# A graph kernel whose last pass gathers twelve source blocks by lists instead of multiplying count matrices, and whose weight columns are copied three or four at a time

**Profile.** The page is one execution under the profiler, slowest core; times in us unless marked ns, Lnnn a source line. Parts: engine busy times, 40 slices in busy tenths (PEclk is TensorE's granted clock), DMA queues, the critical chain, the costliest instruction groups (busy, mean ns, idle before and its releaser), DMA issues.

```text
span 3260.8 us, 58764 instructions
## 1 busy us (share of the span) xinstructions
PE 3066.2 (94%) x18902; PEld 2508.3 (77%) x18902; DVE 2280.0 (70%) x8978; ACT 1777.1 (54%) x4799; POOL 1966.5 (60%) x1956
## 2 busy tenths in 40 slices
PE   6888999999998998799999998999999998999998
PEld 5766777777777776578888886788888877888887
DVE  6868989989998999367777776566666673323333
ACT  3667878878788777444444444344444453232322
POOL 6737777777777777477777777677777770000000
PEclk9999999999999999899999999999999999999999
DMA  6347877877887878767777776776767766444443
GB/s 202 110 163 225 258 236 246 256 242 247 252 251 243 254 250 282 230 196 212 215 215 217 214 218 187 257 214 209 216 208 214 216 194 227 160 151 140 148 171 120
DMA packets 338323, 690.01 MB, mean 212 GB/s; under 512 B 61814, under 2 KB 185532, under 8 KB 337114
## 3 DMA queue, kind: packets, MB, share of 16 engines
q1 hardware_dynamic: 244506, 433.77, 39.7%
q0 software_dynamic: 91568, 250.58, 27.2%
q10 hardware_dynamic: 1936, 1.84, 0.2%
HBM read 495.15 MB, written 190.82 MB: 210 GB/s over the span
## 4 chain that ended last, share of the span: by engine, by line
PE 72%; DVE 10%; DMA 9%; ACT 3%; POOL 3%; issue 2%; SPq 0%; ACTq 0%; DVEq 0%
PE PS L2164 24%; PE PS L2252 15%; PE PS L2210 7%; PE PS L2212 6%; DMA G<-T,idx 5%; PE PS L2118 4%; PE PS L1964 3%; PE PS L1965 2%; PE PS L2091 2%; POOL G L2323 2%; PE PS L2142 2%; DVE soh L1530 2%; PE PS L2178 1%; DVE M L1413 1%; DMA AW<-awp 1%
## 5 line engine op out<-in xcount | busy, mean ns | idle before, releaser
L2323 POOL DMA_INDIRECT G<-T,idx x1800 | 1840.5, 1022 | 640.0 <-issue 254.3
L2164 PE MATMUL PS<-H,aw 128*128 128x256 f32 x4214 | 1077.3, 382 | 14.1 <-DMA aw<-AW 9.3
L2164 PEld LDWEIGHTS PS<-H,aw 128*128 128x128 f32 x4214 | 789.0, 191 | 130.5 <-issue 10.0
L1782 ACT ACTIVATE R<-G,wD 128x256 fp32r<-128x256 f32 x990 | 501.0, 508 | 691.3 <-PE PS L2212 517.9
L1422 DVE SCALAR_TENSOR_TENSOR R<-G,wD,R 128x256 fp32r<-128x256 f32 x990 | 479.6, 484 | 372.1 <-ACT R L1782 368.6
L2212 PE MATMUL PS<-R,Mr 128*128 128x512 f32 x990 | 573.6, 581 | 24.2 <-DVE R L1422 22.6
L2210 PE MATMUL PS<-G,M 128*128 128x257 f32 x1620 | 517.1, 402 | 38.3 <-DMA G<-T,idx 34.8
L2252 PE MATMUL PS<-HH,cr 128*128 128x512 f32 x2205 | 501.5, 389 | 0.3 <-DVE cr L1611 0.2
L2252 PEld LDWEIGHTS PS<-HH,cr 128*128 128x128 f32 x2205 | 413.3, 188 | 88.4 <-DVE cr L1611 2.6
L1840 ACT CAST atp<-PS 128x512 bf16<-128x512 f32 x588 | 335.3, 574 | 125.6 <-PE PS L2091 95.3
L2210 PEld LDWEIGHTS PS<-G,M 128*128 128x128 f32 x1620 | 264.1, 192 | 74.7 <-DMA G<-T,idx 28.1
(11 more groups left out here) (268 smaller groups left out, 3960.8 us busy)
## 6 DMA issues: line engine op xcount, KB each, us to landing
aw<-AW SPq DMA_DIRECT2D x301, 448.0 KB
AT<-atp SPq DMA_DIRECT2D x539, 128.0 KB
br<-AT SPq DMA_DIRECT2D x77, 896.0 KB, 4.9
AW<-awp SPq DMA_DIRECT2D x264, 256.0 KB
G<-T,idx POOLq DMA_INDIRECT x1800
AT<-atf SPq DMA_DIRECT2D x49, 256.0 KB
T<-tst SPq DMA_DIRECT2D x96, 128.0 KB
H<-T SPq DMA_DIRECT2D x12, 896.0 KB, 8.0
```

Source lines behind the costliest of these rows:

```text
L1782: e.activation(R[m % NR][:, 0:D], G[slot][:, 0:D], ACT.Copy, scale=wD[:, k // NC, k % NC:k % NC + 1]).then_inc(s_rw, 1)
L2164: ins = e.matmul(ps, aw[n_ % NAW][:, s_ % 7, :], H[:, s_, :], start=s_ == 0, stop=s_ == NBK - 1)
L2323: e.indirect_dma_start(G[slot][:, 0:D], None, TAB[p][0:N, :], bass.IndirectOffsetOnAxis(ap=idx[:, block_of(p, k), k % NC:k % NC + 1], axis ...
```

**Starting point.**

| | us |
|---|---|
| median of 3 runs | 3260.97 (3257.08 to 3280.19) |
| profiled execution, device time | 3262.61 |
| its span | 3260.8 |
| its mean granted TensorE clock | 0.984 |

**Computes.**

```python
edge_index = jnp.stack([src, dst])
x = _layernorm(x + _L0_gnn_ref(x, edge_index, ...), axis=-1)
x = _layernorm(x + _L1_gnn_ref(x, L1_gnn_W, edge_index), axis=-1)
x = _layernorm(x + _L2_gnn_ref(x, edge_index, edge_weight, ...), axis=-1)   # two aggregations
x = _layernorm(x + _L3_gnn_ref(x, L3_gnn_W, edge_index), axis=-1)

# L3, the last pass: sums over the edges that LEAVE a node, and a loop for each node
deg = segment_sum(ones, src); deg_rsqrt = rsqrt(deg)
h = x @ W.T
msgs = (deg_rsqrt[src] * deg_rsqrt[dst])[:, None] * h[dst]
out = segment_sum(msgs, src, num_segments=N)
```

**Modification.** Six pairs of source blocks, 18 to 23 (`MERGED`), that is the twelve source blocks 36 to 47 and the groups 9, 10 and 11, are no longer built as count matrices and no longer multiplied as such in the last pass. Since the graph is symmetric, the edges that leave a source block go to the dst blocks from which as many come. When the edges of dst block b are sorted into cells, a cell of source pair m now holds the edges with sources in the lower block of the pair from slot 0 upwards, and those of the upper block from slot 127 downwards (`tops`, `OT`, `rank2`, `pick2`, `full`). For a merged pair the cells of dst blocks 2m and 2m+1 of one half are laid over each other in one list of 128 places (`merge`, 15 steps of DVE in pass 2, which fill `key4` and `idx4`). In the last pass POOL gathers 312 chunks of 128 rows of a table `TAB[4]` (which ACT's queue stores during pass 3), ACT rounds them (`rows4_`), DVE makes the one-hot and the remainder (`hot4`, `low4`), and PE multiplies them 348 times (`use4`) between the matmuls of the pieces. 63 pieces are left of 84. Three buffers of `R`, three of `Mr4` and seven of `G4` serve the lists.

In pass 1 the 257th columns are copied three or four at once (`weight_columns`), the permutations `S` have nine places instead of 18, and the weights in `pace()` are other numbers. `prefixT` and the like are set up in the first stage.

The core of the diff:

```diff
+M0, NMP = 18, 6
+MERGED = range(M0, M0 + NMP)
+MB0, MB1 = 2 * M0, 2 * (M0 + NMP)
+KEPT = [m_ for m_ in range(NSG) if 2 * m_ not in MERGED]
+NCOL, NOWN = 25, 4
+NG4, NM4, NR4 = 7, 3, 3
...
-    work = [17.3 if b >= NBW else 13.8 if b in D1 else 12.9 for b in BORDER]
+    work = [17.9 if b >= NBW else 14.4 if b in D1 else 11.5 for b in BORDER]
...
-BUILD0 = [("cellhot", 0), ("pieces",), ("pick", 0), ("pack", 0), ("over", 0), ("less", 0), ("slots", 0), ("load", 0),
+BUILD0 = [("tops",), ("cellhot", 0), ("pieces",), ("pick", 0), ("pick2", 0), ("pack", 0), ("full", 0), ("over", 0), ("less", 0), ("slots", 0), ("load", 0),
...
-    S_ += [(0, ("build", "dup", 0)), (k - 7, ("build", "totals", 0)), (k + 9, ("build", "cells", 0))]
+    S_ += [(k - 8, ("build", "dup", 0)), (k - 7, ("build", "totals", 0)), (k + 9, ("build", "cells", 0))]
...
+            if pair not in MERGED:
+                T_.append((at_ + 1, ("pair", i, j)))
+                if whole:
+                    S_.append((at_ + 2, ("keep", i, pair // 2)))
...
-        V_.append((k + 1, ("low", q)))
+        V_.append((k + 3, ("low", q)))
...
-        S = sb("S", [P, NC, P], BF16)
+        S = sb("S", [P, HC, P], BF16)
...
-        PIECES = [(g, i) for g in range(1, NSG) for i in range(PB_)]
+        PIECES = [(g, i) for g in KEPT[1:] for i in range(PB_)]
...
-        SET = [[PR, PC, PB[0], PB[1]], [PA[0], PA[1], PT, PH]]
+        SIX = [PR, PC, PB[0], PB[1], PA[0], PA[1]]
+        bank4 = lambda s_: (PT, PH)[s_ % 2] if MB0 <= s_ < MB1 else SIX[DENSE4.index(s_) % 6]
+        pitch = (PIECE0[-1] - 36) / len(USES4)
+        use_at = lambda u: 8 + u * pitch
...
+                if p == 4:
+                    w.wait_ge(s_ev, project_at(p, i) + 1)
+                    w.wait_ge(s_t4[i % 4], 16 * (i // 4))
+                    dma(TAB[4][b * P:b * P + rows_of(b), :], H4[0:rows_of(b), b, :], s_t4[i % 4])
...
-            def weight_column(k):
-
-                slot, _ = gather_of(pass_gather(1, k))
+            def weight_columns(i):
+
                 w.wait_ge(s_v, at["wn", 5])
-                w.wait_ge(s_mm, k - NG + 1)
-                b = block_of(1, k)
-                e.copy(G[slot][:, D:D + 1], wD[:, b, k % NC:k % NC + 1]).then_inc(s_wc, 1)
+                w.wait_ge(s_mm, COLUMNS[i][-1] - NG + 1)
+                for ks in runs_of(COLUMNS[i]):
+                    slot, _ = gather_of(pass_gather(1, ks[0]))
+                    b, c = block_of(1, ks[0]), ks[0] % NC
+                    ins = e.copy(Gs[:, slot:slot + len(ks), D], wD[:, b, c:c + len(ks)])
+                ins.then_inc(s_wc, 1)
...
+            def rows4_(n_):
+
+                w.wait_ge(s_g4[n_ % NG4], 16 * (n_ // NG4 + 1))
+                w.wait_ge(s_m4, LAST_USE4[n_ - NR4] + 1 if n_ >= NR4 else 0)
...
+                e.copy(R[n_ % NR4][:, 0:D], G4[:, n_ % NG4, :]).then_inc(s_rw4, 1)
...
+            def hot4(u):
+
+                n_, s_, c = USES4[u]
+                w.wait_ge(s_m4, u - NM4 + 1)
+                done(e.tensor_scalar(Mr4[u % NM4][:, :], iot4[:, :], key4[:, s_ // 2, s_ % 2, c:c + 1], None, ALU.is_equal), ("M4", u))
+
+            def low4(n_):
+
+                both = R[n_ % NR4]
+                w.wait_ge(s_rw4, n_ + 1)
+                done(e.tensor_tensor(both[:, D:2 * D], G4[:, n_ % NG4, :], both[:, 0:D].bitcast(F32), ALU.subtract), ("low4", n_))
...
+            with e.Else():
+                for i in range(4):
+                    w.wait_ge(s_t4[i], 16 * len(range(i, NBK, 4)))
+                for n_, uses in enumerate(CHUNKS4):
+                    s_, c = uses[0]
+                    if n_ >= NG4:
+                        w.wait_ge(s_v, at["low4", n_ - NG4])
+                    e.indirect_dma_start(G4[:, n_ % NG4, :], None, TAB[4][0:N, :],
+                                         bass.IndirectOffsetOnAxis(ap=idx4[:, s_ // 2, s_ % 2, c:c + 1], axis=0)).then_inc(s_g4[n_ % NG4], 16)
```

More of the change, by code:

```diff
@@ L279, with columns, runs_of @@
 PACE = pace()
+def columns():
+    slots = [(2 * NBK + k) % NG for k in range(chunks_of(1))]
+    starts = [k for k, s in enumerate(slots) if s in (0, 4) or k == 0]
+    return [range(a, b) for a, b in zip(starts, starts[1:] + [chunks_of(1)])]
+COLUMNS = columns()
+COLUMNS_AT = {ks[-1] - NG + 1: i for i, ks in enumerate(COLUMNS) if i > 1}
+def runs_of(ks):
+    return [x for x in (range(max(ks[0], a), min(ks[-1] + 1, a + NC)) for a in range(ks[0] // NC * NC, ks[-1] + 1, NC)) if len(x)]
 def spread_units():
@@ L359, in last_place, with positions_of, batches_of, merged_columns @@
     return max(j for j in range(NPOS) if pair_at(b, j) == pair)
+def positions_of(b):
+    return [j for j in range(NPOS) if b >= NBW or b in D1 or pair_at(b, j) not in MERGED]
+def batches_of(b):
+    out = []
+    for j in positions_of(b):
+        if out and len(out[-1]) < CB and out[-1][-1] == j - 1:
+            out[-1].append(j)
+        else:
+            out.append([j])
+    return out
+BATCH0 = [sum(len(batches_of(b)) for b in BORDER[:i]) for i in range(NBK + 1)]
+BATCHES = [(i, batch) for i, b in enumerate(BORDER) for batch in batches_of(b)]
+BATCH = {(BATCHES[n_][0], j): (n_, q) for n_ in range(len(BATCHES)) for q, j in enumerate(BATCHES[n_][1])}
+PAIRED = [(i, j) for i, b in enumerate(BORDER) for j in positions_of(b) if pair_at(b, j) not in MERGED]
+PAIR_COUNT = {x: n_ + 1 for n_, x in enumerate(PAIRED)}
+def merged_columns(own):
+    if own not in MERGED:
+        first = M0 + (own < M0)
+        return [(0, NMP, first)]
+    return [x for x in ((0, own - M0, M0), (own + 1 - M0, NMP, own + 2)) if x[0] < x[1]]
+def merged_chunks():
+    out = []
+    for g in range(NMP):
+        whole = [m_ for m_ in range(NCOL) if m_ != M0 + g]
+        out += [[(2 * g, m_)] for m_ in whole]
+        out += [[(2 * g, NCOL + i), (2 * g + 1, NCOL + i)] for i in range(NOWN)]
+        out[-1] += [(2 * g, SELF), (2 * g + 1, SELF)]
+        out += [[(2 * g + 1, m_)] for m_ in whole]
+    return out
+CHUNKS4 = merged_chunks()
+USES4 = [(n_, s_, c) for n_, uses in enumerate(CHUNKS4) for s_, c in uses]
+LAST_USE4 = [max(u for u, x in enumerate(USES4) if x[0] == n_) for n_ in range(len(CHUNKS4))]
+DENSE4 = [s_ for g in KEPT for s_ in range(4 * g, min(4 * g + 4, NBK))]
 def build_steps():
@@ L443, in behind @@
             out[12].append(("split",))
+            for i in range(15):
+                out[40 + 4 * i].append(("merge", i))
         if engine == 2:
             out[3].append(("bad",))
+            out[110].append(("bad4",))
         if engine != 1:
@@ L836, in program @@
         W2 = sb("Wt1", [P, 2, D])
-        G = [sb(f"G{i}", [P, D + 1]) for i in range(NG)]
+        Gs = sb("Gs", [P, NG, D + 1])
+        G = [Gs[:, i, :] for i in range(NG)]
         onehots = ExitStack()
@@ L1543, in behind_ @@
                     done(e.memset(keyS[96:128, ETAIL:EC], 8192), "pad")
+                elif kind == "merge":
+                    merge(i)
                 elif kind == "split":
@@ L2120, in behind_ @@
                     ins.then_inc(s_wg, 1)
+                elif kind == "bad4":
+                    w.wait_ge(s_v, at["bad4"])
+                    e.matmul(PC[:, 1:2], ones[:, :], bad4[:, 2:3], start=True, stop=True).then_inc(s_bad, 1)
                 elif kind == "bad":
@@ L2263, in tensor @@
                     head(n)
+                uses = list(range(len(USES4)))
                 for j in range(len(PIECES)):
-                    piece(j)
+                    piece(j, uses)
+                for u in uses:
+                    use4(u)
         def gpsimd(e):
```

409 lines of the change are left out of this document (300 added, 109 removed).

**After the run.** The kernel now needs 0.95% less time.

The changed kernel takes 3238.11 us in the median of 6 runs (3231.53 to 3245.39), the kernel before 3265.74 us in 6 (3257.08 to 3280.19). The ratio is 0.9905, with a 95% interval from 0.9886 to 0.9924. The forecast was 3223 us, with a range from 3188 to 3256. In a second series the ratio was 0.9926 (0.9901 to 0.9952), so the change is worth 0.7 to 1.0%.

The account below looks back on a forecast made before the run. PE was taken to bound the last pass and passes 2 and 3, no single engine pass 1. Terms -54.5 + 12 + 4.5 + 3 + 6 - 12 + 3 = -38 us gave 3223 us against the median, range 3188 to 3256.

Parts of the forecast that it names:

- 240 matmuls fewer: Last pass: 588 matmuls of 128x512 go and 348 come for the lists, 240 fewer at 0.2272 us, -54.5 us.
- What feeds the lists: Last pass: list roundings on ACT, remainders and one-hots on DVE come late behind casts, +12 us (0 to 35).
- POOL's side: Last pass: 312 new gathers at 1.25 us, 390 us under 446, cost nothing while 56 us of slack covers holds.
- first rival: Last pass: PE waits for gathers, ACT or DVE more than charged; pass 480 to 495 us, total 3250 us; chance 0.20.
- Pass 1: Dropped pairs, one-hots, evictions and copies against added DVE and rank steps: -12 us (-40 to +27).
- second rival: Pass 1: ACT's 170 us less work kept PE waiting before; pass 1 falls by 40, total 3195 us; chance 0.20.
- First stage: End of the first stage: `tops`, 9 us on DVE, delays `dup` and POOL's first gather, +6 us (3 to 10).
- Head: Start of the last pass, paced by transfers: seven gathers and last `TAB[4]` stores add 0.9 MB, +3 us (0 to 6).
- passes 2 and 3: 15 merge steps on DVE and 49 stores issued from ACT, while PE sets the time: +3 us (0 to 12).
- Tail: After the last matmul: another closing, root and scale, and three more normalizations, +4.5 us (3 to 6).
- rival on the other side: Last pass: rounds of R's three buffers reach 5.3 us in most rounds, 551 us, total 3315 us; chance 0.07.
- signs: Profile readings named beforehand: last-pass length, PE share and waits, gather times, first gather, pass 1 busy times, limits on stage changes.

**Why the prediction held, and where its steps did not.**

- **240 matmuls fewer, -54.5 us: right in count, a little off in price.** I let the 0.2272 us stand for the matmuls that stay. They came every 0.2315 us outside the stalls, which is 8 us of the stretch, put at nothing in the sum; its cause stays open. Waits already met cost nothing that can be read.
- **What feeds the lists, +12 us within 0 to 35: mis-sized.** This is the step that failed. The stretch is 36.6 us over the old price of its matmuls: 28.4 us of stalls for the +12, and the 8.1 of the slower pitch. I charged the excess of one round over the three buffers at 31 casts of ACT. Parting ACT's casts gave 0.9 us alone, which is nothing within the scatter, parting DVE's 10.8. A DVE cast holds the remainder, the one-hot and POOL, and with closings beside it remainders stood up to 4.4 us behind their rounding.
- **POOL's side at nothing, as long as its slack covers it: gathers were held, but are not shown to be what PE mostly waited for.** The row that I had, the gather of 2.84 us beside two long operations of DVE, showed the price, and I used it for the first rival alone. It held 24 times in the stretch, by some 1.5 us each, 36 us. At 0.27 us a chunk a hold is made good after six chunks, about half the way to the next DVE cast, and gathers landed in 3.5 us in the median. By the trace the cover mostly sufficed: PE's waits have late gathers behind them at one remove for 3.0 us, and with four buffers ACT waited 84.6 us for gathers in a stretch as long. What the held gathers cost by longer detours stays open. The Trainium skill (SBUF — State Buffer, Who interferes with whom) says that GpSimd is blocked for the whole of a DVE instruction in a two-port mode that was issued first. The trace agrees in that all 24 ended 0.12 or 0.81 us behind the end of a cast, and so does the kernel without DVE casts (967 ns for 1089). It differs in that 11 of the 24 had begun up to 0.52 us ahead of the cast and were held all the same. Which mode the casts ran in no run shows. Row 82.76, which I took for the same thing, is another case: its two operations are TENSOR_TENSOR, not casts, and the gather ended 0.82 us behind the second.
- **The first rival, the lists starve (480 to 495 us): this is what the last pass did,** with 483.1. Its mechanism, gathers held by 28 DVE casts, came for 24 of them, though what shows on PE is mostly DVE's own order. The total lay outside its 3244 to 3258 only because pass 1 gave more.
- **Pass 1, -12 us within -40 to +27: right in sign, off by 17 us, measured -29.** What is taken out was priced well: I had -18 for the pairs and -9 for the one-hots, -27 in all, and the kernel with all pairs shows 27 to 30 with the pace, 20 without. What is added I priced at +19 by the engines' shares of the chain (DVE +13, ranks +6), and it cost 0 within the scatter. Here the chain's share of an engine told what removing work is worth, and not what adding work costs: 42 us more on DVE (I had 64) left no mark. That they fell into its idle time is the likely reading, not a tested one. The second rival (-40 by ACT's relief) fell: 61 us of copies put back on ACT moved nothing. ACT's relief was over-priced too: 93 us less busy, not 170, and 778 us where I wrote near 700.
- **First stage, +6: right,** +7.1, and shown by moving `tops`. **Head, +3, passes 2 and 3, +3: right** (+3.9, +3.3), not tested apart. **Tail, +4.5 (3 to 6): +2.4,** a little under its range, not tested apart.
- **The rival on the other side,** rounds of 5.3 us in most of the pass, did not come: most rounds met no cast, as argued.

That the sum came within 7 us is luck: the two misses, +24 and -17, cancel. The range of 34 us to either side would have held either of them alone. Of the signs that I named, four came (PE above 93% busy, its waits for the remainder, the first gather, no stage out by more than its bound) and four were missed, if not by much: the stretch took 483.1 us for 450 to 480, the gathers 1.09 us for 1.0, ACT 778 us for 700 and DVE 1007 for above 1010 in pass 1.

**What to carry to other kernels.**

- When a steady small-step pipeline is laid into a pass, cut the long operations beside it. Seven parts of 512 columns for one of 3584 cost 20 us of busy time on each engine and won 15 us of the stretch, by an edit of due times.
- For a chain of short steps that must keep up, take each link's own order where a long operation stands in it, and ask what else that operation holds; a sum of busy times over the stage does not show it (DVE was busy 331 of 483 us). A fourth buffer of R and of the one-hot won 7 us, parting the casts 15.
- Work removed from two busy engines together paid (37 us of DVE and 28 of PE, with the pace, gave 27 to 30), column copies removed from the third (61 us of ACT) paid nothing, and 42 us more on DVE cost nothing that could be seen. Price the three apart.

**What the runs showed of the hardware.**

- All 24 long gathers of the changed kernel are tied to the end of a DVE cast bf16 to fp32r (2.02 to 2.23 us). The 11 that began up to 0.52 us ahead of a cast ended 0.12 us behind its end, the 13 that began inside one 0.81 or 0.82 us behind. But a gather that had begun 0.57 us or more ahead of the cast was not held: ten overlap one and took 0.94 to 1.08 us. In the trace:

```profile
2760.73 2.67 POOL L2657 DMA_INDIRECT G<-T,idx  x1 [0.30 <-DVE Mr L1884]
...
2761.25 2.02 DVE L1843 CAST cr<-br 128x3584 fp32r<-128x3584 bf16 x1
```

  2763.40 against 2763.27 here; 2798.06 against 2797.25 in the stretch shown further up. The same casts on ACT held no gather.
- Casts are held in turn, by less: seven that began 0.57 to 0.72 us behind the start of a gather took 2.08 to 2.23 us, the other whole ones 2.02 to 2.04.
- After a stall of over 0.1 us in front of a matmul of a list, PE's next matmul of a piece started 0.11 us later than the pitch in 28 of 29 cases: a stall costs PE that much more than the wait itself.
- With the lists between, the matmuls that stalled for nothing came every 0.2315 us, before every 0.2269, at the same granted clock of 1.00.
- The same program text gave pass 1 in lengths 11 us apart (1091.4 to 1102.7), with granted clocks of 0.977 to 0.981. Differences of one profile below that say nothing.
